# Reordering VectorE's and ScalarE's work within the steps of a vision tower's first phase

**Profiler page.** One profiled execution on the slowest core, in us unless ns is written; L12 is line 12 of the kernel. 1 busy time (PEld: TensorE's weight loads), 2 busy tenths in 40 slices (PEclk: granted clock), 3 DMA queues, 4 the chain that ended last, 5 costly groups with the idle time before them and its releaser, 6 DMA issues.

```text
span 753.9 us, 15200 instructions
## 1 busy us (share of the span) xinstructions
PE 677.8 (90%) x5080; PEld 502.2 (67%) x5080; DVE 518.4 (69%) x1493; ACT 410.3 (54%) x850; POOL 274.4 (36%) x309
## 2 busy tenths in 40 slices
PE   2788999999999998729999999899999999999984
PEld 1556666666666666519999998646666666666654
DVE  2266787777777777565657657468797987978644
ACT  3557777778777775523343643334454535445342
POOL 1111333334333433343666655542451624424020
PEclk9999999999999999858999999999999999999997
DMA  7300000000000000034432221210012020000001
GB/s 214 108 5 5 18 19 19 19 19 19 19 19 18 20 18 23 12 88 113 147 108 74 78 73 48 81 56 2 21 36 57 0 57 1 28 29 1 29 0 57
DMA packets 51028, 33.16 MB, mean 44 GB/s; under 512 B 14468, under 2 KB 47480, under 8 KB 50712
## 3 DMA queue, kind: packets, MB, share of 16 engines
q1 hardware_dynamic: 45372, 22.35, 11.0%
q0 software_dynamic: 4416, 9.09, 3.4%
q10 hardware_dynamic: 1164, 0.76, 0.4%
HBM read 18.90 MB, written 14.72 MB: 45 GB/s over the span
## 4 chain that ended last, share of the span: by engine, by line
PE 78%; DVE 10%; issue 3%; ACT 3%; POOL 2%; DMA 2%; ACTq 0%; POOLq 0%; DVEq 0%; SPq 0%
PE p_ps_a L1540 13%; PE ps_y L1137 9%; PE p_ps_r L493 5%; PE p_ps_s L482 4%; PE p_ps_s L1527 4%; PE p_ps_s L1529 4%; PE p_ps_s L1528 4%; DVE p_prob L806 3%; PE p_ps_r L498 3%; PE ps_h L1127 2%; PE ps_h L1128 2%; PE ps_h L1129 2%; PE p_ps_m L537 2%; PE p_ps_m L431 2%; DVE p_stat L792 2%
## 5 line engine op out<-in xcount | busy, mean ns | idle before, releaser
L1664 ACT ACTIVATE p_prob<-p_ps_s,p_top_n 128x1024 f32<-128x1024 f32 x64 | 71.4, 1116 | 130.2 <-DVE p_top_n L1745 130.2
L1540 PE MATMUL p_ps_a<-p_prob,p_xs 128*128 128x512 f32 x256 | 121.4, 596 | 1.7 <-DVE p_xs L1753 1.7
L1745 DVE TENSOR_REDUCE p_top_n<-p_ps_s 128x1 f32<-128x1024 f32 x64 | 78.0, 1218 | 26.1 <-PE p_ps_s L1529 25.4
L1100 POOL DMA_INDIRECT yt_dram<-y_sb,to x74 | 72.2, 975 | 61.6 <-DVE y_sb L1248 44.6
L806 DVE TENSOR_TENSOR p_prob<-p_ps_s,p_causal 128x1024 f32<-128x1024 f32 x64 | 78.0, 1219 | 12.2 <-PE p_ps_s L482 12.2
L376 POOL DMA_INDIRECT xs_dram<-p_send,p_row_i x64 | 62.7, 980 | 39.8 <-ACT p_send L773 18.9
L1137 PE MATMUL ps_y<-w,hid 128*128 x592 | 72.1, 275 | 0.5 <-DVE y_sb L1248 0.5
L1540 PEld LDWEIGHTS p_ps_a<-p_prob,p_xs 128*128 128x128 f32 x256 | 45.1, 190 | 38.9 <-issue 36.8
L1527 PE MATMUL p_ps_s<-p_x_hi,p_k_hi 128*128 128x512 f32 x128 | 67.5, 527 | 3.0 <-ACT p_prob L1664 2.4
L385 POOL TENSOR_TENSOR p_x_lo<-p_xnT,p_x_hi 128x512 fp32r<-128x512 f32 x16 | 20.5, 1280 | 135.6 <-ACT p_xnT L662 135.6
L1137 PEld LDWEIGHTS ps_y<-w,hid 128*128 128x128 f32 x592 | 69.2, 192 | 0.7 <-issue 0.7
(11 more groups left out here) (275 smaller groups left out, 1616.4 us busy)
## 6 DMA issues: line engine op xcount, KB each, us to landing
xe<-xs_dram SPq DMA_DIRECT2D x37, 129.0 KB, 2.2
out<-p_o_sb SPq DMA_DIRECT2D x16, 256.0 KB, 2.4
p_back<-yt_dram SPq DMA_DIRECT2D x7, 512.0 KB, 4.6
w<-in_L_ffn_w SPq DMA_DIRECT2D x12, 256.0 KB, 5.3
yt_dram<-y_sb,to POOLq DMA_INDIRECT x74
xs_dram<-p_send,p_row_i POOLq DMA_INDIRECT x64, 2.4
we<-in_L_ffn_We SPq DMA_DIRECT2D x4, 256.0 KB, 3.0
be<-in_L_ffn_be SPq DMA_DIRECT2D x1, 1024.0 KB, 5.6
```

The source lines that it names most:

```text
L1100: pool.indirect_dma_start(out=m.yt_dram, in_=y_sb[(j - 1) % NY][:, s, :], in_offset=None, out_offset=bass.IndirectOffsetOnAxis(ap=to[(j - ...
L1540: mm = pe.matmul(half(ps_a, hf), xs[i][:, :], half(prob[i], hf), start=(kt == 0), stop=(kt == TPB - 1))
L1664: act.activation(prob[(8 * u + kt) % NP][:, :], ps_s[kt % 2][:, :], ACT.Exp, bias=top_n[:, kt:kt + 1], accum_out=sum_s[:, kt:kt + 1]).then ...
L1745: dve.tensor_reduce(top_n[:, kt:kt + 1], ps_s[kt % 2][:, :], AXX, ALU.max, negate=True).then_inc(S["top"], 1)
```

**Timings so far.**

| what | value |
|---|---|
| time, median of 3 | 756.16 us (756.09 to 757.95) |
| the profiled execution's time | 755.68 us |
| its span | 753.9 us |
| mean granted TensorE clock | 0.973 of full speed |
| TensorE matmuls busy, from 60 to 260 us | 187.8 us of 200 |
| VectorE busy, from 60 to 260 us | 149.0 us of 200 |
| ScalarE busy, from 60 to 260 us | 154.9 us of 200 |
| one step, from the last tile's products at 133.74 us to those at 151.45 us | 17.71 us |
| one mask (L806) | 1.22 us |
| statistics of four tiles (L792), their aggregation (L799) | 0.86 us and 0.38 us |
| second norm's shift (L911) | 0.15 us |

**Task.**

```python
h = x.reshape(b, s, 29) @ W + pe
# layer 0, retention on layernorm(h), in blocks of 512 tokens
q, k, v = x @ W_Q, x @ W_K, x @ W_V                   # 8 heads of 16
out = ((q @ k.T) / sqrt(16) * decay) @ v              # causal, decay per head
h = h + silu(x @ W_G + group_norm(out)) @ W_O
# layer 0, mixture of 6 experts on layernorm(h): top 1 by gate, gelu MLP of 512
probs = softmax(layernorm(h) @ w_gating)
...
# layer 1: full attention, one head of 128, then one of 16 experts per image
```

**Change tried.** Nothing is added or removed. On VectorE, in a step, the second norm's statistics (group n-2) move from ahead of the first state update to behind the second mask, the group norm's product t1 and the embedding's addition; t1 moves ahead of that addition; the second state update, the clamp tc and the third mask come ahead of the second norm's shift and of the next tokens' statistics (group n+2); the third state update comes ahead of the gate's product act_T. On ScalarE, the roots of the second norm (group n-2) move behind the copies hT, gT and kk, and the roots of the next tokens' norm (`inverse`) move behind the three exponentials of the gate, directly ahead of `normal`.

```diff
--- before.py
+++ after.py
@@ -721,14 +721,6 @@
                 need(act, S["t1"], n - 1)
                 act.activation(rstd[:, :], lvar[:, :], ACT.Exp, scale=-0.5).then_inc(S["rstd"], 1)
             if p2:
-                act.wait_ge(S["st2"], 2 * (n - 1))
-                act.activation(lv2[:, :], mv2[:, :, 1], ACT.Ln, bias=eps[:, 0:1]).then_inc(S["r2"], 1)
-                act.activation(lv3[:, :], mv2[:, :, 1], ACT.Ln, scale=1.0 + LN_EPS, bias=eps_2[:, 0:1]
-                               ).then_inc(S["r2"], 1)
-                act.wait_ge(S["r2"], 4 * (n - 2) + 2)
-                need(act, S["route"], 6 * (n - 2))
-                act.activation(r3[:, :], lv3[:, :], ACT.Exp, scale=-0.5).then_inc(S["r2"], 1)
-                act.activation(r2[:, :], lv2[:, :], ACT.Exp, scale=-0.5).then_inc(S["r2"], 1)
                 act.wait_ge(S["hT_ps"], n - 1)
                 need(act, S["lg_ps"], n - 2)
                 copy(hT[:, :], ps_j[:, :], "hT")
@@ -739,9 +731,18 @@
                                ).then_inc(S["g"], 1)
                 act.wait_ge(S["k_ps"], n + 2)
                 copy(kk[(n + 1) % 2][:, :], ps_m[1][:, :], "k")
-            if nx2 and n != -1:
-                inverse(n + 2)
+            if p2:
+                act.wait_ge(S["st2"], 2 * (n - 1))
+                act.activation(lv2[:, :], mv2[:, :, 1], ACT.Ln, bias=eps[:, 0:1]).then_inc(S["r2"], 1)
+                act.activation(lv3[:, :], mv2[:, :, 1], ACT.Ln, scale=1.0 + LN_EPS, bias=eps_2[:, 0:1]
+                               ).then_inc(S["r2"], 1)
+                act.wait_ge(S["r2"], 4 * (n - 2) + 2)
+                need(act, S["route"], 6 * (n - 2))
+                act.activation(r3[:, :], lv3[:, :], ACT.Exp, scale=-0.5).then_inc(S["r2"], 1)
+                act.activation(r2[:, :], lv2[:, :], ACT.Exp, scale=-0.5).then_inc(S["r2"], 1)
             if nx2 and n < 0:
+                if n != -1:
+                    inverse(n + 2)
                 normal(n + 2)
             if p1:
                 act.wait_ge(S["tc"], n)
@@ -890,35 +892,35 @@
                 dve.tensor_tensor(vare[:, :].rearrange("p (c t) -> p c t", c=GT),
                                   ps_m[1][:, :].rearrange("p (c t) -> p c t", c=GT),
                                   eps_scale[:, :].unsqueeze(1).to_broadcast([P, GT, P]), ALU.add).then_inc(S["vare"], 1)
-            if p2:
-                stats("r2", stat2, mv2, "h1", "st2", n - 2, 4 * (n - 2))
             if cur:
                 carried(n, 0)
                 masked(n, 1)
+            if p1:
+                dve.wait_ge(S["rstd"], 2 * n)
+                dve.wait_ge(S["cen"], n)
+                need(dve, S["t2"], n - 1)
+                dve.tensor_tensor(t1[:, :], cen[:, :], rstd[:, :], ALU.mult).then_inc(S["t1"], 1)
             if nx2:
                 dve.wait_ge(S["h0_ps"], n + 3)
                 o = n % 2
                 dve.tensor_tensor(h[:, (n + 2) * GN:(n + 3) * GN].rearrange("p (c d) -> p c d", c=GT), ps_s[:, :, 0:P],
                                   pe_c[:, o * GT:(o + 1) * GT, :], ALU.add).then_inc(S["h0"], 1)
+            if p2:
+                stats("r2", stat2, mv2, "h1", "st2", n - 2, 4 * (n - 2))
+            if cur:
+                carried(n, 1)
             if p1:
-                dve.wait_ge(S["rstd"], 2 * n)
-                dve.wait_ge(S["cen"], n)
-                need(dve, S["t2"], n - 1)
-                dve.tensor_tensor(t1[:, :], cen[:, :], rstd[:, :], ALU.mult).then_inc(S["t1"], 1)
+                dve.wait_ge(S["t2"], n)
+                dve.tensor_scalar(tc[:, :], t2[:, :], SILU_MIN, None, ALU.max).then_inc(S["tc"], 1)
+            if cur:
+                masked(n, 2)
             if p2:
                 dve.wait_ge(S["r2"], 4 * (n - 2) + 3)
                 need(dve, S["send"], n - 2)
                 dve.scalar_tensor_tensor(nm2[:, :], mv2[:, :, 0], -1.0, r3[:, :], ALU.mult, ALU.mult
                                          ).then_inc(S["nm2"], 1)
-            if cur:
-                carried(n, 1)
             if nx2:
                 stats("r1", stat1, mv1, "h0", "st1", n + 2, 2 * (n + 2))
-            if p1:
-                dve.wait_ge(S["t2"], n)
-                dve.tensor_scalar(tc[:, :], t2[:, :], SILU_MIN, None, ALU.max).then_inc(S["tc"], 1)
-            if cur:
-                masked(n, 2)
             if p2:
                 route(n - 2)
             if nx2:
@@ -951,12 +953,12 @@
                 dve.wait_ge(S["setup_ps"], 3)
                 dve.scalar_tensor_tensor(wgate[:, 0:E0], ps_r[:, 0:E0], -1.0 / P, wgate[:, 0:E0], ALU.mult, ALU.add
                                          ).then_inc(S["wgate"], 1)
+            if cur:
+                carried(n, 2)
             if p1:
                 dve.wait_ge(S["sig"], 3 * n)
                 need(dve, S["wo_ps"], n - 1)
                 dve.tensor_tensor(act_T[:, :], tc[:, :], sg[:, :], ALU.mult).then_inc(S["act_T"], 1)
-            if cur:
-                carried(n, 2)
             if cur:
                 masked(n, 3)
             if p2:
```

**Outcome.** Faster: a run takes 0.69% less time than it did.

The kernel after takes 751.68 us (median; 750.9 to 753.93) against 757.41 us for the kernel before in the same session: a ratio of 0.9931, 95% interval 0.9911 to 0.995. It is faster by 5.2 us (3.8 to 6.7): clear of the noise, and small, 0.7%. Timed again later beside other kernels, the ratio was 0.9948 (0.9929 to 0.9966), 3.9 us.

A forecast was written before the change was run, and what follows sets the result against it. TensorE was taken to bound the first phase. 12 full steps gaining 2.4 us, the two last mask steps gaining 1.5 and the first two losing 0.5 were summed to about 3.2 us faster: 753.0 us, range 747.5 to 757.5.

The forecast's parts named there:

- The pause ahead of the transposes of h: TensorE's recurring wait behind the first state update, 5.0 us in all: should go, gaining 0.45 us in a full step.
- the next tokens' chain: VectorE from second state update to shift, 3.94 us, then ScalarE's normalisation: 0.27 us longer, so TensorE waits there.
- The pause for the third mask: TensorE's wait ahead of the third tile's attention products, 0.53 us in one step: moves to the next tokens' transposes.
- steps 0 and 1: First two steps of the first phase: lose 0.5 us, as the root's latency is no longer hidden there.
- steps 2 to 13: The 12 full steps of the first phase: 0.45 us gained less 0.27, so 0.2 each, 2.4 us together.
- steps 14 and 15: The two last steps with masks: no next tokens, so both pauses' gains are kept, 1.5 us.
- ScalarE's reordered copies have slack: ScalarE in the first phase: claimed its copies' new order has slack; no size given.
- The way to the other side: First phase: statistics delay the activation's chain and third mask, normalised tokens come 0.5 us later each step, giving 759 us.

**Why the prediction was right, and where its sum was not.**

**The main cause: VectorE's statistics of the second norm no longer stand ahead of the first state update.** The state update frees the bank that the transposes of h write. With that move (the ScalarE roots behind the copies, which it needs, and two small VectorE operations moved with it) but the third mask left in its place the first phase took 307.0 us, with the whole change 307.1 in the same session, and 311.8 before; its time was 0.9944 of before (0.9928 to 0.996), that of the whole change 0.9948 (0.9929 to 0.9966). With the third mask moved alone the time was 1.0000 of before (0.9986 to 1.0015). The two small operations were not tried apart; but the stretch from the second state update to the end of the step is 9.78 us long before and 9.79 with this move, so the gain lies ahead of it, where the first state update starts 0.95 us earlier in one step and 0.5 in the next.

**Direction and total.** Forecast was a gain of 3.2 us, to 753.0 us; measured 751.68 us, 5.2 us less by ratio (3.8 to 6.7), and 4.5 us less in the first phase by the two profiles. The range, 747.5 to 757.5 us, held the time before as well. The forecast's terms as written (2.4 and 1.5 gained, 0.5 lost) make 3.4; 3.2 comes out with the unrounded 0.18 us a step (0.45 less 0.27).

**The pause ahead of the transposes of h goes.** Right. Before, they started 4.22 us into the step; the scores ahead of them allowed 3.90 in one step and 3.45 in the next (the carry of the eighth tile is left out). After, they start at 3.90 and 3.45. So 0.32 and 0.77 us were to be had; the profile shows 0.25 and 0.70 as idle. The forecast took 0.45, the mean of the idle time.

**What came back of it.** Missed: the forecast let the whole of this gain reach the end of the step, but for the next tokens' chain. The embedding's matmuls write the bank that the second mask reads, and that mask starts when its scores are done: it was not made earlier by as much as TensorE was. They started 5.48 us into the step before and start at 5.40 and 4.96 after, so only 0.08 and 0.52 of the 0.32 and 0.77 were kept. That this was a bound of its own is shown by the run with the key projection put ahead of the embedding's matmuls (and the third mask left in its old place): the step fell from 17.60 to 17.20 us.

**The pause for the third mask moves rather than vanishes.** Right in kind: the third tile's products no longer wait, and the transposes of the next tokens do, 0.21 in most steps. The forecast put a loss of 0.27 a step on it, as the next tokens' chain on VectorE (second state update to shift) grows. The chain did grow, from 3.94 to 4.15 us (4.01 with the third mask left in its place), but the loss was nil: from the second state update to the end of the step it is 9.78 us before and 9.76 after. What the third tile gains is waited for again before the step ends. Against the kernel with the mask left in its place, the third tile's products start 0.59 us earlier in the step, the third carry 0.37 (it waits for the routing instead, up to 0.35 recorded, which the forecast had not named), the transposes of the keys 0.26, and the transposes of the next tokens 0.05 later. Moving the third mask changes who waits inside that stretch, not its length.

**The terms of the sum,** each from the difference between the two profiles at the same TensorE instruction (step 15 ends at the last tile's products):

| stretch | forecast gain | measured gain |
|---|---|---|
| steps 0 and 1 | -0.5 us | 0.3 us |
| steps 2 to 13 | 2.4 us (0.2 each) | 3.0 us (0.33 in steady pairs, 17.93 to 17.60) |
| steps 14 and 15 | 1.5 us | 0.6 us |
| behind them, to the first expert matmul | none | 0.6 us |
| second and third phase | none | -0.5 us |

Step 0 also began 0.2 us earlier in the profile after. In a full step the forecast counted 0.45 as gained and 0.27 as lost; to be had were 0.55 on average, 0.24 came back at the embedding's matmuls, and the third mask's move cost nothing. So the loss had nearly the right size in the wrong place, and the gain was taken too small, from the idle time that the profile shows and not from where the scores end. In steps 0 and 1 no second norm and no routing load VectorE. The forecast loss came there, as a wait of 1.03 and 1.04 us for the next tokens where there was none, but it had left out the gain: pauses of 1.09 and 1.42 us for masks became none and 0.26. It is the third mask's move that pays there: with the mask left in its place steps 0 and 1 were as long as before. Two steps lost by it: step 3 took 18.58 us instead of 18.01 (the x transposes behind it wait 0.62 us for the row numbers, behind the tables of the first experts) and step 5 17.88 instead of 17.71; with the mask left in its place they took 18.01 and 17.60, and steps 2 to 13 gained 3.6 us instead of 3.0. In steps 14 and 15 the third mask's move paid next to nothing: in step 14 its products had no pause before either, and in step 15 they wait 0.27 us where it was 0.33. Only the pause of 0.70 ahead of the transposes of h in step 14 was gained; in step 15 there was none. The misses in steps 0 and 1 (0.8 us too low) and in 14 and 15 (0.9 too high) offset each other, and the total came out near partly by that.

**"ScalarE's reordered copies have slack,"** says the forecast. True of the new order, and misleading: the copies' place is what makes the new order possible. With ScalarE's old order and VectorE's new one the kernel took 816.1 us, 7.8% more than before. The Trainium skill, "TensorE: Matmul & The Clock Gate", section "Architectural detail: the array is 16× 32×32, not 1× 128×128", calls ScalarE and VectorE strict first in, first out. The trace agrees: the copy of h, ready at 155.26 us, started at 159.45, behind a root that waited for statistics, though ScalarE idled 3.39 us. Part of that loss goes with the clock: the granted clock of TensorE, 1.00 from 60 to 300 us in the kernel before, was 0.92 and less in some steps of that run, and these took up to 22.6 us where a step at full clock took 20.8. In the tail of the phase the new place of the copies also goes with a gain (0.6 us from the last tile's products to the first expert matmul): in the last step the logits waited 0.69 us for the copy of h, and 1.78 before.

```profile
323.80 2.02 PE L557 MATMUL p_ps_j<-p_wgate,p_hT 128*128 128x96 f32 x8 [1.78 <-ACT p_hT L662]
```

is before, and after it is

```profile
318.77 2.02 PE L557 MATMUL p_ps_j<-p_wgate,p_hT 128*128 128x96 f32 x8 [0.69 <-ACT p_hT L662]
```

**The way to the other side** (a third mask that cannot start on time, and tokens 0.5 us late in each step) did not come: the third mask started 10.22 us into the step before and 8.53 after, and TensorE waited 0.21 us for the tokens in most steps.

**What to carry to other kernels.**

When TensorE waits for an in-order engine, look for what stands ahead of the awaited operation and is needed later; then follow TensorE on to the next bank that the same engine must free, because the saved time comes back there if that operation is not made earlier too. A large line in the table of waits is no estimate: here 8.7 us of waits for masks were worth nothing and 5.0 us ahead of the transposes of h were worth nearly the whole gain, since only the former lay inside a stretch that another chain of the same length closes. Where an operation moves later on one engine, move what waits for it on the next engine as well, or everything behind it in that engine's order stalls.

**What the runs showed of the hardware that was not expected.**

The second and third phase, which no run changed, differ by up to 3.1 us between kernels (412.5 to 415.6 us), and the granted clock of TensorE goes with it. From 720 to 730 us it was 1.00 in the whole change and 0.83 with the statistics moved and the third mask left in its place (columns: stretch, length, TensorE busy, granted clock, DMA share, GB/s):

```profile
720.00:730.00 10.00, 9.65 (x37) 1.00 0.00 0
```

```profile
720.00:730.00 10.00, 9.64 (x26) 0.83 0.01 2
```

That third phase took 251.2 us from its first to its last attention product, and 249.5 in the whole change; each kernel was profiled in two sessions, and they agree within 0.1 us.

The second phase starts at half clock (1.2 of 2.4 GHz). TensorE was granted half clock already in the thin tail of the first phase (0.50 from 313 to 327 us before, busy 8.0 of 14 us), and then waited some 12 us for the sorted rows. The first matmul of 0.28 us in place of 0.41 came 2.5 us behind the first expert matmul in the kernel before and 3.7 us in the kernel after. In the rows below the busy times are those of TensorE, its weight loads, VectorE, ScalarE and GpSimd, and the granted clock stands behind them, 0.80 and 0.50:

```profile
343.00:345.00 2.00, 2.00 (x16) 2.00 (x15) 0.36 (x2) 0.86 (x1) 0.00 (x0) 0.80 0.30 70
```

```profile
338.00:340.00 2.00, 2.00 (x11) 2.00 (x11) 0.47 (x1) 0.47 (x1) 0.00 (x0) 0.50 0.28 69
```

The first is before (first expert matmul at 341.34), the second after (336.58). The time from the first expert matmul to the first attention product was 142.2 us before and 142.6 after, which is nearly all of the 0.5 us that the second and third phase lost. With the third mask left in its place the full clock came back 5.0 us behind the first expert matmul and this stretch took 143.3 us; in the whole change of the same session it came back after 3.2 us, and the stretch took 142.3. What sets the moment of either change was not tried. For a gain of a few microseconds the length of the phase that was changed is the surer measure than the time of the whole.
